# The low half of Q's last block moves from the vector engine to the pool engine

### What does this kernel compute?

```python
Q = (hidden_states @ Wq.T + bq).reshape(b, t, H, HD).transpose(0, 2, 1, 3)
latent = latent_keys.reshape(L, H, HD)
attn_logits = jnp.einsum('bhtd,lhd->bhtl', Q, latent) / math.sqrt(HD)
topk_logits, topk_idx = jax.lax.top_k(attn_logits, K_TOP)
```

### Which lines change?

The low half of block 3 was made by VectorE, behind the low half of the second norm's last rows, and counted on a semaphore of its own, `q_lo3`. It is now made by GpSimd, as the other three, and counted on `q_lo`. The waits of TensorE and ScalarE are recounted: three blocks per chunk become four. In the first stage GpSimd's all-reduce of the maxima (`all_maxima(1)`) stays behind block 2, and so stands ahead of block 3.

```diff
-        q_lo3 = sem("q_lo3")
@@ TensorE, logits
-                            wait(pe, q_lo, i, KD - 1, b + 2)
-                            if b:
-                                wait(pe, q_lo3, i, 1, 1)
+                            wait(pe, q_lo, i, KD, 2 * b + 2)
@@ ScalarE, q
-                        wait(act, q_lo, i, KD - 1, m - 1)
+                        wait(act, q_lo, i, KD, m - 1)
@@ ScalarE, vw
-                    if m == 0:
-                        wait(act, q_lo, i, KD - 1, KD - 1)
-                    elif m == 1:
-                        wait(act, q_lo3, i, 1, 1)
+                    if m < 2:
+                        wait(act, q_lo, i, KD, KD)
@@ GpSimd, body
                     for m in range(KD):
-                        if m < 3:
-                            low_q(m)
+                        low_q(m)
                         if ffn and m == 0:
                             rstd_x(-1, 3)
                         if kind == "first" and m == 2:
                             all_maxima(1)
@@ VectorE, body
-                def low_q():
-
-                    wait(dve, q_hi, i, KD, KD)
-                    dve.tensor_tensor(qaT[1][:, 3, :], p32[:, 1, :], qaT[0][:, 3, :], ALU.subtract).then_inc(q_lo3, 1)
@@ VectorE, first stage
                     dve.tensor_reduce(mg[:, 2:3], mx[:, 2:5], AX.X, ALU.max).then_inc(mg_ready, 1)
-                    low_q()
                     powers(1)
                     ternarise(2)
```

### What did one profiled run look like?

How to read it: one execution, slowest core, us unless ns; L and a number is a source line. 1 busy time by engine, 2 the same in 40 slices (tenths; PEclk the granted TensorE clock), 3 DMA queues, 4 the chain that set the end, 5 groups by cost and what they waited for, 6 DMA issues and landing times. The chain is left out here.

```text
span 1194.9 us, 16632 instructions
## 1 busy us (share of the span) xinstructions
PE 1046.1 (88%) x5044; PEld 487.4 (41%) x5044; DVE 782.7 (65%) x2781; ACT 520.5 (44%) x793; POOL 456.7 (38%) x374
## 2 busy tenths in 40 slices
PE   2623598999899998999899989999899999998997
PEld 1322243444444443444444444444444444443443
DVE  6499775975488375965498476965498467936433
ACT  4577454533445424534445434434444443532330
POOL 1138132552256232643256233633256233632230
PEclk9856698999899998999899998999899999999999
DMA  7831321123301231123301321123202320121000
GB/s 223 323 105 36 71 54 53 36 41 84 88 18 35 72 78 44 35 53 74 85 18 35 85 65 44 36 53 81 79 18 41 85 68 1 36 53 39 15 1 36
DMA packets 152448, 74.60 MB, mean 62 GB/s; under 512 B 136768, under 2 KB 136768, under 8 KB 151360
## 3 DMA queue, kind: packets, MB, share of 16 engines
q1 hardware_dynamic: 152384, 73.95, 24.8%
HBM read 31.99 MB, written 8.39 MB: 34 GB/s over the span
## 5 line engine op out<-in xcount | busy, mean ns | idle before, releaser
L573 PE MATMUL ug<-X1T,TU 128*128 128x512 f16 x1024 | 251.3, 390 | 19.9 <-DVE ugt L1194 15.6
L573 PE MATMUL ug<-X1T,TG 128*128 128x512 f16 x1024 | 241.9, 379 | 0.0
L977 POOL TENSOR_TENSOR hT<-ugt,hT 128x512 f16<-128x512 f32 x128 | 148.0, 1156 | 220.8 <-ACT hT L815 219.8
L583 PE MATMUL ring<-TD,hT 128*128 128x512 f16 x1024 | 224.5, 379 | 0.0
L808 ACT ACTIVATE ugt<-ug,cu 128x512 f32<-128x512 f32 x128 | 87.8, 686 | 185.1 <-PE ug L573 184.2
L573 PEld LDWEIGHTS ug<-X1T,TU 128*128 128x128 f16 x1024 | 100.6, 100 | 150.0 <-DVE ugt L1194 28.3
L1189 DVE SCALAR_TENSOR_TENSOR ugt<-ugt,ug 128x512 f32<-128x512 f32 x128 | 87.0, 680 | 98.6 <-ACT ugt L808 98.6
L573 PEld LDWEIGHTS ug<-X1T,TG 128*128 128x128 f16 x1024 | 100.2, 98 | 121.0 <-issue 0.4
L583 PEld LDWEIGHTS ring<-TD,hT 128*128 128x128 f16 x1024 | 99.6, 98 | 122.0 <-ACT p L797 2.5
L964 POOL TENSOR_TENSOR Lb<-Lb,v 128x1024 f32<-128x1024 f32 x32 | 82.3, 2571 | 66.4 <-DVE Lr L1226 59.2
L1226 DVE MATCH_REPLACE8 Lr<-v,Lb 128x68 f32<-128x68 f32 x512 | 102.3, 212 | 0.0
(11 more groups left out here) (170 smaller groups left out, 1562.9 us busy)
## 6 DMA issues: line engine op xcount, KB each, us to landing
x_in<-in_L_attn_hidden_states SPq DMA_DIRECT2D x8, 1024.0 KB, 4.9
out_dram<-Lr SPq DMA_DIRECT2D x32, 256.0 KB, 3.3
x<-in_L_attn_hidden_states SPq DMA_DIRECT2D x28, 256.0 KB, 3.5
hT<-in_L_ffn_W_up SPq DMA_DIRECT2D x8, 512.0 KB, 7.8
hT<-in_L_ffn_W_down SPq DMA_DIRECT2D x8, 512.0 KB, 4.1
TD<-in_L_ffn_W_gate SPq DMA_DIRECT2D x4, 512.0 KB, 11.2
TU<-in_L_attn_Wq SPq DMA_DIRECT2D x1, 1024.0 KB, 7.8
TG<-in_L_attn_Wv SPq DMA_DIRECT2D x1, 1024.0 KB, 9.2
```

Of the source, the lines that this page charges most:

```text
L573: last = pe.matmul(ug[:, 2 * (e % 2) + s, :], w[:, k, e * P:(e + 1) * P], X1T[:, b, k, :], start=(k == 0 and b == 0), stop=(k == KD - 1 an ...
L583: last = pe.matmul(ring[:, bank, :], hT[:, a, e, t * P:(t + 1) * P], td[:, e, :], start=(e == 0 and a == 0), stop=(e == NE - 1 and a == 1))
L977: pool.tensor_tensor(hT[:, 1, e, :], ugt[:, 2 + e % 2, :], hT[:, 0, e, :], ALU.subtract).then_inc(h_lo, 1)
```

### How fast was the old version?

| | before |
|---|---|
| median of 3 runs | 1194.86 us (1194.04 to 1199.66) |
| profiled execution, span | 1194.9 us |
| mean granted TensorE clock of that execution | 0.946 |
| TensorE (PE) busy | 1046.1 us, 88% |
| VectorE (DVE) busy | 782.7 us, 65% |
| ScalarE (ACT) busy | 520.5 us, 44% |
| GpSimd (POOL) busy | 456.7 us, 38% |
| low blocks of Q on POOL | 24, 1.15 us each |
| low blocks of Q on DVE | 8, 0.69 us each |
| TensorE idle until a DVE low block | 26.1 us, 7 times, longest 4.6 us |

### What did the forecast say?

The prediction took TensorE to bound the loop. From 1194.9 us it added 3.3 us for seven later stages and 4.5 us for the first stage, giving 1202.7 us, range 1198.5 to 1210.

### Did it help?

The kernel now needs 0.6% more time.

| | before | after |
|---|---|---|
| median | 1196.2 us (4 runs, 1194.04 to 1199.66) | 1203.53 us (4 runs, 1202.43 to 1204.31) |
| ratio to before, with its 95% interval | | 1.006 (1.0045 to 1.0075) |
| profiled execution: time, span | span 1194.9 us | 1204.31 us, span 1202.2 us |
| mean granted TensorE clock | 0.946 | 0.935 |
| TensorE busy | 1046.1 us | 1045.8 us |

The kernel became slower by 0.6%, 7.2 us by the ratio. A span and a time are not the same number: in each timed run of the changed kernel the time is about 2 us above the span (1204.31 us for 1202.2), so the profiled execution of the kernel before, with a span of 1194.9 us, took about 1197 us by the same difference (an estimate). That its span equals the median time of the first three runs is a coincidence of two different measures.

The account below looks back on a forecast made before the run.

Parts of the forecast that it names:

- The first stage: First stage: the fourth block runs only after the all-reduce, delaying the logits' second half and VectorE's maxima; 4.5 us lost.
- The wait in front of the second half of the logits: Loop: GpSimd takes 1.16 us for the last low block, VectorE 0.69, so TensorE starts 0.47 us later per stage.
- That growth: Seven stages behind the first: the 0.47 us longer TensorE wait adds up in full, 7 x 0.47 = 3.3 us.
- TensorE is the limit in the loop: Loop: TensorE sets the pace and idles 4.43 us before the logits' second half, which needs Q's last low block.
- VectorE's freed 0.69 us: Loop: the time VectorE no longer spends on the block gains nothing, since it next waits for TensorE.
- The strongest way to the other side: First-stage delay vanishes in later waits, leaving the loop's 3.3 us or less: about 1198 us; within 0.5% given 0.25.

### Why the prediction held as a whole, and where its sum was off

The main cause of the slowdown is the first stage: there the fourth low block of Q stands behind an all-reduce on GpSimd, and changing this stage alone made the kernel 3.5 us slower (ratio 1.0029, 1.0017 to 1.0041). The whole change cost 7.2 us by its first measurement (ratio 1.006) and 5.3 us by a second one (1.0044), so that this is half to two thirds of it; changing the loop alone cost 0.8 us, not clear of nothing, and the rest is open.

**The forecast as a whole**: 7.8 us slower, 1202.7 us in a range of 1198.5 to 1210. Measured 1203.53 and 1202.54 us. It was made of 4.5 us for the first stage and 3.3 us for the rest; the first held, the second did not. That the total came so near is luck in part, twice over. The parts, measured each alone, are 3.5 and 0.8 us, 4.3 together. And the sum started from 1194.9 us, a span, where the kernel before took 1196.2 us beside the first measurement and 1197.34 and 1196.44 us in more runs: from those, the 7.8 us lead to 1204.0 to 1205.1. Against the result by ratio, 7.2 or 5.3 us, the forecast is 0.6 or 2.5 us too high.

**The first stage, said to lose 4.5 us because the block falls behind the all-reduce and the idle stretches on either side of it.** This held in mechanism, and in size within the interval of 2.0 to 4.9 us. In the profile of the changed kernel the third block ended at 47.24 us, the all-reduce ran at 53.67, the fourth block at 60.84, and TensorE's second half of the logits started at 62.13; forecast were 62.6 for the block and 63.8 for the logits. VectorE waited 4.17 us for the second half of the maxima; forecast were 4.2. Measured where the next stage's first Q matmul starts, the three profiles with VectorE making the block in the first stage have 168.47, 169.49 and 169.88 us, and the four with GpSimd making it behind the all-reduce have 172.02, 173.56, 173.91 and 174.47: 4.2 us between the means. That the order is the cause was shown by changing it alone: with the all-reduce behind the fourth block the next stage starts at 170.55 us and the kernel takes 1200.35 us, ratio 1.0019 (1.0009 to 1.0029). The 1.3 us that remain there against the mean of 169.28 may be the fourth block's 1.15 us, by which the all-reduce comes later, but the three profiles behind that mean differ by 1.4 us themselves. Of TensorE's 13.6 us of new waiting only about 4.2 us came through, because VectorE could not use the logits earlier: it was itself held by the all-reduce until 54.08 us (55.45 before), and then had weights to prepare and the first half of the maxima to take until 60.27. The Trainium skill (GPSIMD Engine Reference, Instruction dispatch) says that the first call to a freshly loaded library on this engine pays a load of about 6 us with no instruction to be seen in the profile. The traces agree in kind: the all-reduce stood behind 6.44 to 7.88 us of idle put down to "issue" in each profile, and in that of the kernel before GpSimd's queue has its last `MODIFY_POOL_CONFIG` at 48.1 us, right behind the third block's end at 47.87. That the idle is a load is not shown more directly than this. They show besides that the way back costs as much, 6.80 to 7.24 us ahead of the next ordinary operation, and it was this second stretch that the moved block ran into.

**The wait in front of the second half of the logits, said to grow by 0.47 us in each of seven stages, as 1.15 us of GpSimd's follow where 0.69 us of VectorE's did.** It grew, and by somewhat more: with only the loop changed TensorE's waits for low halves of Q took 35.4 us in all for 31.6 before, 3.8 us more. In five middle stages it idled 4.99 us on average for 4.39.

**That growth, said to go to the end whole, 7 x 0.47 = 3.3 us.** This is the step that failed. With the change made in the loop alone the kernel took 0.8 us more (ratio 1.0007, 0.9997 to 1.0017, which is -0.4 to 2.0 us). The sum treated the matmuls behind the wait as fixed in length. They are not. In five middle stages of the kernel before, the stretch from the start of the second half of the logits to the feed-forward's first activation took 7.17 to 7.60 us, 7.46 on average; with the loop alone changed, 6.89 to 7.04, 6.97 on average. TensorE leaves the idle at 1.2 GHz, by a granted clock of 0.50, and comes back to 2.4 GHz among the first of the feed-forward's matmuls. The work behind the wait that fell to 1.2 GHz was 4.50 to 5.39 us before, 5.09 on average, and 3.96 to 4.27 us, 4.13 on average, with the loop changed. That is 0.96 us less, which at half speed makes the stretch 0.48 us shorter: the shortening that was measured. It has two parts. TensorE came to the work 0.60 us later, so that more of the low clock passed in idle. The other 0.36 us is that the clock fell and returned earlier, counted from the start of the idle: it fell after 2.66 us on average before and after 2.30 us with the loop changed. So 0.60 us more of idle cost 0.11 us in a middle stage. Why the clock fell earlier is open; no run holds the clock still. The five stages as a whole, 132.67 to 133.23 us long before, were 132.98 to 133.23 us with the loop changed.

**That TensorE is the limit in the loop.** This held, and was tested by adding more. With GpSimd working the block twice in the loop, 1.23 us more in each of seven stages or 8.6 us, the kernel with only the loop changed went from a ratio of 1.0007 to 1.0084, 9.2 us (the two ratios are from two chips). So the loop is bound where the forecast said, and what was given back of the first half microsecond was not given back of the next 1.2: the work at 1.2 GHz behind the wait was 4.25 us on average, for 4.13. It was not the same in each stage. With the doubled block, five stages that idled alike, 6.13 to 6.25 us, worked 5.56, 3.70, 2.71, 5.61 and 3.65 us at 1.2 GHz behind the wait, and were 135.09, 134.06, 133.63, 135.08 and 134.09 us long. The Trainium skill (TensorE: Matmul & The Clock Gate, What's actually happening) says that the number of matmuls run at the lower clock at the start of a kernel changes from run to run of the same kernel. These stages show a change of the same kind within one execution.

**That VectorE's freed 0.69 us would buy nothing.** No run isolated it, but the traces speak for it: VectorE's next work is released by TensorE through the feed-forward's activations, and with only the loop changed its idle ahead of that grew from 98.6 to 117.0 us in total. Of these 18.4 us, 12.5 are idle that VectorE used to have ahead of the block in seven stages, and 4.8 are the seven blocks of 0.69 us themselves: the freed time became idle.

**The strongest way to the other side, that the first stage's delay would vanish further on.** It did not; the part that vanished was the loop's.

What stays open: the sum of the parts, 3.5 and 0.8 us, is under both measurements of the whole, by 2.9 us for the first (7.2 us) and 1.0 us for the second (5.3 us). The second is well inside the intervals, the first at their edge; it rests on four runs of each kernel. Its four runs of the changed kernel split by the granted clock: 1204.31 and 1204.26 us at a mean of 0.935 and 0.938, 1202.79 and 1202.43 us at 0.944. In the first profile of the changed kernel the second stage is 1.6 us longer than before (135.54 for 133.91 us), with 7.90 us for 6.74 between the second half of the logits and the first activation; in the profile of the second measurement that stretch took 6.63 us. In five middle stages the same program idled 4.81 us and worked 4.90 us at 1.2 GHz on average in the first profile, and 5.01 and 4.04 us in the second. A part of the difference may thus be where the clock happened to return, which no run was made to control.

### What carries over to other kernels?

When an operation moves to another engine, read that engine's program order in every variant of the loop body, the first one above all: here a block of 1.15 us landed behind an operation that keeps GpSimd from ordinary work for some 14 us, and that cost 3.5 us, where the slower engine cost 0.8 us in all seven stages behind it, not clear of nothing. Where TensorE's clock falls within a wait, a change of that wait by half a microsecond may be repaid behind it: here 3.8 us of added idle came out as 0.8. Adding more on purpose, here 1.2 us in each stage, showed that the path was bound there all the same. A sum that is to give a time starts from a time and not from a span.

### What did the runs show of the hardware?

- Changing between an all-reduce and ordinary operations cost GpSimd idle time in both directions, each time, not only at the first all-reduce: ahead of the second all-reduce of the maxima 6.44 to 7.88 us in eight profiles, behind it 6.80 to 7.24 us, and 8.33 to 9.36 us behind the all-reduce before it. No instruction that counts as busy fills these stretches. Their length differs from execution to execution by up to 1.4 us, and the first stage seems to move with it: in the three profiles with VectorE making the block there, the all-reduce at 54.20, 55.05 and 55.69 us went with a next stage that started at 168.47, 169.49 and 169.88 us.
- The same subtraction of 128x512 numbers took 1.15 us on GpSimd and 0.69 us on VectorE.
- After an idle of 4.3 us TensorE ran at 1.2 GHz for the second half of the logits (256-column matmuls 0.42 us long and 0.21 us apart, for 0.27 and 0.11 at 2.4 GHz) and for the first few matmuls of the feed-forward. How much of that work was slow differed between stages with equal idle: 2.71 to 5.61 us behind 6.13 to 6.25 us, as the granted clock fell anywhere from 2.07 to 4.98 us after the start of the idle.
